# Moving the small tasks of a software-pipelined attention kernel between the slots of a period

## What was changed

Eight small tasks change slots, and with the place of gate_t and k3 their order changes. In the linear attention the two exps of the keys become a function of their own, at one slot each and ahead of the queries' exp; the queries' softmax, transpose, context products, their sums and the reads of the attend results move to later slots. Nothing is added to the work or taken from it.

```diff
-                      13: "scale0", 14: "q3", 16: "gate_t", 17: "k3", 19: "scale1", 21: "xt+",
-                      23: "logits+", 24: "q0+", 26: "k0+", 29: "scale2"}
+                      13: "scale0", 14: "q3", 16: "k3", 18: "gate_t", 19: "scale1", 20: "xt+",
+                      22: "logits+", 23: "q0+", 25: "k0+", 28: "scale2"}
...
-        B_MAX, B_EXP, B_SOFTMAX, B_QT = 13, 12, 14, 16
-        B_CTX, B_SUM, B_ATT, B_OUT = (18, 21, 23), (19, 21, 23), (25, 26), (25, 27)
+        B_MAX, B_EXP_KEYS, B_EXP, B_SOFTMAX, B_QT = 13, (12, 13), 14, 16, 18
+        B_CTX, B_SUM, B_ATT, B_OUT = (19, 21, 23), (20, 22, 24), (25, 26), (26, 27)
...
                 nc.scalar.activation(b_e[:, :, :], b_q[:, :, :], ACT.Exp).then_inc(b_e_ready, 1)
-                for k in range(2):
-                    rows = slice(k * BUCKET, (k + 1) * BUCKET)
-                    nc.scalar.activation(b_k[rows, k, :, :], s_qkv[rows, :, C:2 * C], ACT.Exp).then_inc(b_k_ready, 1)
+
+            def b_exp_keys(m, k):
+                rows = slice(k * BUCKET, (k + 1) * BUCKET)
+                act.wait_ge(s_qkv_ready, (m + (B + 1)) * NT)
+                nc.scalar.activation(b_k[rows, k, :, :], s_qkv[rows, :, C:2 * C], ACT.Exp).then_inc(b_k_ready, 1)
...
                 else:
+                    if u in B_EXP_KEYS:
+                        b_exp_keys(m, B_EXP_KEYS.index(u))
                     if u == B_EXP:
                         b_exp(m)
```

## What the kernel has to compute

```python
x = x + attn_a(layernorm(x))   # small attention: 16 heads of 8; within one token, between heads
x = x + ffn(layernorm(x))      # 8-head attention (64 wide) over 512 tokens, top-3 of 8 heads gated
x = x + attn_b(layernorm(x))   # linear attention: softmax of q, exp of k, bucketed causal sums
x = x + ffn(layernorm(x))

# attn_b, in buckets of 64 tokens:
q = softmax(q, axis=-1) * HEAD_DIM ** -0.5
k = exp(k)
context = exclusive_cumsum(einsum('bhnsd,bhnse->bhnde', k, v))
den = einsum('bhnsd,bhnd->bhns', q, exclusive_cumsum(sum(k)))
attn = einsum('bhnsd,bhnde,bhns->bhnse', q, context, 1 / max(den, 1e-6))

# ffn: p = softmax(q k^T / 8); out = p v; (out @ Wo + bo) * gate, summed over heads
```

## Baseline

| | before |
|---|---|
| median of 3 runs | 1267.28 us (1265.28 to 1267.78) |
| profiled execution | 1268.3 us, span 1266.6 us |
| TensorE busy | 1118.8 us (88%) |
| VectorE busy | 889.5 us (70%) |
| ScalarE busy | 842.5 us (67%) |
| GpSimd busy | 441.2 us (35%) |
| chain that ended last | PE 67%, DVE 19%, ACT 6%, issue 6% |

### Profiler output for the unedited kernel

How to read it: one execution, slowest core, us unless ns; L and a number is a source line. 1 busy time by engine, 2 the same in 40 slices (tenths; PEclk the granted TensorE clock), 3 DMA queues, 4 the chain that set the end, 5 groups by cost and what they waited for, 6 DMA issues and landing times.

```text
span 1266.6 us, 21241 instructions
## 1 busy us (share of the span) xinstructions
PE 1118.8 (88%) x6552; PEld 783.9 (62%) x6552; DVE 889.5 (70%) x1662; ACT 842.5 (67%) x1989; POOL 441.2 (35%) x280
## 2 busy tenths in 40 slices
PE   2126899898999989899999999999999999999997
PEld 1124567566656756666676666766676676667674
DVE  6997988979788888975665566665655665565542
ACT  1104777676767777686776768677777777677774
POOL 7662847657473756711111111111111111111100
PEclk7556999999999999999999999999999999999999
DMA  3003323232333223223332333233332322333330
GB/s 116 0 0 84 84 61 81 68 83 50 74 83 83 66 58 83 66 65 78 84 72 58 77 83 77 56 83 91 76 70 70 83 72 60 91 84 92 84 92 9
DMA packets 56942, 90.07 MB, mean 71 GB/s; under 512 B 8648, under 2 KB 14800, under 8 KB 56912
## 3 DMA queue, kind: packets, MB, share of 16 engines
q1 hardware_dynamic: 56912, 89.70, 30.2%
HBM read 3.68 MB, written 2.10 MB: 5 GB/s over the span
## 4 chain that ended last, share of the span: by engine, by line
PE 67%; DVE 19%; ACT 6%; issue 6%; DVEq 0%; DMA 0%; POOL 0%; SPq 0%; ACTq 0%; POOLq 0%
PE heads_out L1279 17%; PE turned L1261 13%; PE scores L1253 8%; PE scores L1254 7%; DVE s_o L953 4%; PE misc L1207 4%; PE misc L1209 3%; PE misc L1208 3%; PE side L1315 3%; DVE neg_max L865 3%; ACT probs L659 3%; DVE a_s L918 2%; DVE f_xn L812 2%; PE side L1292 2%; PE misc L1231 1%
## 5 line engine op out<-in xcount | busy, mean ns | idle before, releaser
L865 DVE TENSOR_REDUCE neg_max<-scores 128x1 f32<-128x512 f32 x512 | 347.4, 681 | 268.4 <-PE scores L1254 267.5
L659 ACT ACTIVATE probs<-scores,neg_max 128x512 f32<-128x512 f32 x512 | 355.8, 695 | 101.3 <-DVE neg_max L865 99.5
L665 ACT ACTIVATE probs_t<-turned 128x512 f32<-128x512 f32 x512 | 308.1, 602 | 146.2 <-PE turned L1261 145.0
L1261 PE MATMUL turned<-ident,probs 128*128 128x128 f32 x2048 | 309.7, 274 | 16.1 <-ACT probs L659 15.7
L1261 PEld LDWEIGHTS turned<-ident,probs 128*128 128x128 f32 x2048 | 248.1, 141 | 80.5 <-ACT probs L659 31.6
L1253 PE MATMUL scores<-k_lo,q_rows 128*128 128x512 f32 x512 | 256.5, 501 | 5.8 <-DMA k_twice<-k_hi 5.8
L1279 PE MATMUL heads_out<-probs_t,v_sb 128*64 128x512 f32 x1024 | 236.7, 605 | 0.7 <-ACT probs_t L665 0.7
L531 POOL TENSOR_TENSOR scale_w<-gate,recip 128x512 f32<-128x512 f32 x64 | 67.1, 1048 | 423.6 <-DVE recip L870 423.6
L1254 PE MATMUL scores<-k_twice,q_rows 128*128 128x512 f32 x512 | 203.5, 398 | 0.0
L1279 PEld LDWEIGHTS heads_out<-probs_t,v_sb 128*64 128x64 f32 x1024 | 68.4, 138 | 128.8 <-issue 127.9
L404 POOL TENSOR_TENSOR a_prod<-a_p,s_qkv 128x2048 f32<-128x2048 f32 x27 | 124.7, 4617 | 57.5 <-ACT a_p L685 27.2
(11 more groups left out here) (149 smaller groups left out, 1507.5 us busy)
## 6 DMA issues: line engine op xcount, KB each, us to landing
q_rows<-q_hi SPq DMA_DIRECT2D x128, 256.0 KB, 3.8
k_twice<-k_hi SPq DMA_DIRECT2D x256, 128.0 KB, 2.9
q_rows<-q_lo SPq DMA_DIRECT2D x128, 128.0 KB, 3.7
out_dram<-x_all SPq DMA_DIRECT2D x8, 256.0 KB, 2.4
probs_t<-in_L_ffn_Wkv_dram SPq DMA_DIRECT2D x1, 512.0 KB
x_all<-in_L_attn_a_x_dram SPq DMA_DIRECT2D x1, 256.0 KB, 2.7
probs_t<-in_L_ffn_Wq_dram SPq DMA_DIRECT2D x1, 256.0 KB
wo<-in_L_ffn_Wo_dram SPq DMA_DIRECT2D x1, 256.0 KB
```

What stands on the lines that cost most here:

```text
L659: nc.scalar.activation(probs[:, u % 4, :], scores[u % 3][:, :], ACT.Exp, bias=neg_max[:, u:u + 1], accum_out=row_sum[:, u:u + 1]).then_inc ...
L665: nc.scalar.activation(probs_t[:, h % 4, :, t * P:(t + 1) * P], turned[u % 2][:, :].rearrange("p (c q) -> p c q", c=NT), ACT.Copy)\
L865: nc.vector.tensor_reduce(neg_max[:, u:u + 1], scores[u % 3][:, :], AX.X, ALU.max, negate=True)\
L1261: last = nc.tensor.transpose(tile_of(turned[u % 2], c), probs[:, u % 4, c * P:(c + 1) * P], ident[:, :])
```

## Measured

Change in run time: +3.8%.

| | before | changed |
|---|---|---|
| median | 1266.47 us (1265.28 to 1267.78, 4 runs) | 1314.3 us (1312.0 to 1317.97, 4 runs) |
| ratio | | 1.038, 95% interval 1.0352 to 1.0409: slower |
| profiled span | 1266.6 us | 1316.3 us |

What follows compares the result with a forecast made beforehand. TensorE was taken to bound the kernel. Removed waits -14.7, second attend +9.6, slot-16 chain +7.2 in linear and +5.4 in small periods gave +7.5 us, so 1274.8 us, shaded up to 1277 us, range 1262 to 1292.

Steps and rivals of the forecast that it cites:

- 1.8 us of waits come back in each linear period: TensorE's waits of q3 for scale 0 (1.0 us) and of the queries' transpose (0.8 us) go: 14.7 us over eight periods.
- the second attend waits 1.2 us: At slot 26 TensorE waits for VectorE's read of the first attend result behind the row maximum: 9.6 us over eight periods.
- VectorE's fuller slot 16, and scale 1 behind gate_t's copy: k3's lower part and softmax before maximum 19, then exp 19, gate_t's copy, scale 1: 0.9 us per linear period, 7.2 us.
- a rounding up: From 1274.8 to 1277 us, for ScalarE's copy of the queries' transpose behind gate_t and before the first context product.
- the same chain costs 0.9 us in each small period: VectorE busy without a gap, k3's old wait for gate_t moving on to scale 1: 5.4 us over six periods.
- The strongest way to end faster: Lookahead absorbs VectorE's slot 16, only the attend wait is paid, six small periods win 1.1 us: about 1256 us; faster 0.19.

## Looking back

### Why the prediction was wrong

The prediction was slower by 10.5 us (1277 us, range 1262 to 1292) from a balance of waits removed and added. The direction was right; the loss was 47.8 us, 4.6 times as large. In what follows a period is the 32 slots of one sequence; a linear period carries the linear attention as well (eight of them, 72.6 us before), a small period the small attention (six, 72.3 us before).

**The main cause.** The small task k3 now stands ahead of gate_t, and gate_t one slot ahead of scale 1, in one PSUM bank. On VectorE k3's lower part comes ahead of row maximum 19, and on ScalarE the copy of gate_t comes behind exp 19, which waits for that maximum. Scale 1 needs the bank that this copy reads, and the values product stands behind scale 1. In a small period scale 1 waits 2.6 us instead of 1.6, and in five of the six TensorE's clock falls behind it. With gate_t alone put back ahead of k3 the changed kernel fell from 1314.3 to 1283.7 us, so this pair holds 30.6 us. The small tasks' moves without those of the linear attention cost 17.0 us; the rest of the 30.6 us comes only with the two together. The second cause is that VectorE reads the sums of the context products and the first attend result a slot later: with these reads alone put back it took 1298.2 us (16.1 us), and with both put back 1268.0 us, 0.16% above the kernel before.

**That 1.8 us of waits come back in each linear period (14.7 us in all).** This step failed first: by the waits it was 0.6 us, some 5 us in all. Of the two waits, q3's 1.0 us for scale 0 went. The wait of the queries' transpose, 0.8 us behind a residual add, became 1.2 us behind the softmax, since the softmax at slot 16 stands behind k3's lower part and the output scaling. With gate_t put back ahead of k3 it is 0.2 us. A wait that is removed by naming what ended it is only removed if the next one to end comes earlier; here it came later.

**That the second attend waits 1.2 us, since VectorE reads the first one's result behind a maximum.** Right: 1.3 us in the trace of the changed kernel. The maximum and the attend steps, laid end to end against one turn on TensorE, gave it.

**That VectorE's fuller slot 16, and scale 1 behind gate_t's copy, cost 0.9 us in each linear period.** The chain was named rightly and sized too low. Scale 1 waits 0.8 us for gate_t, and the first context product 0.6 us for the copy of the queries' transpose. For that copy the prediction had only a rounding up, 2.2 us in all against 5 us measured. It does not hang on gate_t: with gate_t put back the same wait is 0.9 us, and 0.9 us is also the largest wait of the period with both causes put back.

**A wait that the prediction didn't have.** The second context product waits 1.0 us in each linear period: the first one's sums moved from slot 19 to 20, behind the maximum and the lower part of xt, which itself had moved to slot 20. VectorE in the changed kernel:

```profile
844.05 0.69 DVE L869 TENSOR_REDUCE neg_max<-scores 128x1 f32<-128x512 f32 x1 [7.01 <-PE scores L1258]
845.12 0.69 DVE L839 TENSOR_TENSOR xt_lo<-misc,xt_hi 128x512 fp32r<-128x512 f32 x1 [0.38 <-ACT xt_hi L629]
845.73 0.29 DVE L1008 COPY a_prod<-side 128x144 f32<-128x144 f32 x1
```

What I had asked for the attend (who reads the shared bank, and behind what) was not asked for the context products. The balance of a linear period, by waits: -1.0 for q3, +0.4 transpose, +0.8 scale 1, +0.6 and +1.0 context products, +1.3 attend, -0.3 for a turn (the transpose of a unit's exp), is +2.8 us; with 0.7 us more busy time it is the 3.5 us measured (76.1 against 72.6 us), 28 us in eight periods. The prediction had +0.3 us (-1.8 + 1.2 + 0.9).

**That the same chain costs 0.9 us in each small period.** The wait itself was near: 1.2 us, from the one period with the wait of 2.62 us and a full clock (73.5 us, with the small tasks moved alone). What was missing is the clock, for which the prediction had no term. After the longer wait the granted clock went from the upper level, 2.4 GHz, to 1.2 GHz for about 3.4 us in each small period behind the first, another 1.6 us (75.1 against 73.5 us). Over the whole kernel there are ten such stretches against three, so seven more, an estimate of 11 us from the difference of 1.6 us. The sum 28 + 7 (six times 1.2) + 11 = 46 us accounts for nearly all of the 47.8 us. It leaves open what the first stretch costs, which is 10.2 us long instead of 3.4: up to the gate exp of that period the changed kernel had lost only 1.6 us.

The Trainium skill, "TensorE: Matmul & The Clock Gate", section "HAM oscillation — how this bites in real kernels", describes a wait of TensorE, there for a DMA, that comes back in every tile and throttles it anew in every one, so the cost is paid each time. By that rule, the trace agrees in four of the five small periods behind the first of the kernel with the small tasks moved alone (75.1 us) and not in the other (73.5 us, the same wait of 2.62 us and a full clock).

**The strongest way to end faster** was that two units of lookahead absorb VectorE's slot 16. They did not: exp 19 waited 2.24 us for its maximum in a small period.

**What stays open.** A linear period takes 76.1 us in the changed kernel and 74.7 us with gate_t put back ahead of k3 (or with the linear attention's slots alone), but the small tasks' slots alone take it only from 72.6 to 72.8 us. So most of these 1.4 us need both parts, with gate_t behind k3, and that is shown. By the waits they are the transpose (1.2 against 0.2 us) and scale 1 (0.8 against none), less 0.3 us at the first context product. That they come from the softmax and k3's lower part both standing ahead of maximum 19 was my explanation and is neither shown nor refuted: with the softmax one slot earlier, still ahead of that maximum, the kernel took 1311.2 us and the wait stood at gate_t's transposes. Where the granted clock falls and where not, at the same wait, was not settled.

### What to carry to other kernels

When tasks share one buffer in turn, check each neighbour: the next task can't start before the last reader of the one before it. So don't put a task whose reader comes late right ahead of the next one: gate_t one slot ahead of scale 1, with k3 ahead of both, cost 30.6 us here. Read a moved slot on every engine's queue, also for the maximum and exp that now stand ahead of the read, and do it for every group that shares the bank. Count a new wait on a nearly full TensorE at more than its length, since the granted clock may fall behind it: here 1.2 us became 2.8 us.

### What the runs showed of the hardware that I had not expected

The granted clock fell to 1.2 GHz in a kernel whose TensorE is busy for 87% of the span, behind three waits of 0.43, 1.12 and 2.62 us between 375 and 382 us. With waits of about 1.14 and 1.58 us in the same place of the kernel before, the clock stayed full in four of the five periods of the small attention between 166.6 and 529.8 us (72.3 us) and fell in one (74.0 us). In two linear periods of the changed kernel (from 617 and from 771 us) it fell though no wait in the 15 us ahead of it was longer than 1.23 us.

A group of matmuls is a little slower behind a wait even at full clock. The first line is a context product of the kernel before, without a wait ahead of it, the third one of the changed kernel behind its wait, each with the instruction that follows:

```profile
881.04 0.90 PE L1336 MATMUL side<-s_qkv,b_k 128*128 128x144 f32 x6
881.68 0.48 PE L1253 MATMUL scores<-k_lo,q_rows 128*128 128x512 f32 x1
...
846.76 1.00 PE L1340 MATMUL side<-s_qkv,b_k 128*128 128x144 f32 x6 [0.97 <-DVE a_prod L1011]
847.50 0.49 PE L1257 MATMUL scores<-k_lo,q_rows 128*128 128x512 f32 x1
```

The six matmuls took 0.90 us and 1.00 us, and the next one started 0.64 and 0.74 us behind the first of them. So such a restart cost about 0.1 us here.
